# A DLRM tower on one core: unit 2's compares gapped and begun in the Gram, transposes set behind later lookups, eight looked-up fields in the last block

## The chip, the cores and the metric

The kernel runs on one core of one Trainium2 chip. The metric is the device time of one execution in microseconds (us); lower is better. Engines are named as in the profile: PE (TensorE; PEld is its weight load), DVE (VectorE), ACT (ScalarE), POOL (GpSimd), SP (SyncE, which only issues DMAs).

## The reference

For 2048 samples, 26 embedding rows of 128 numbers are fetched from 26 tables, and with a dense row they make 27 vectors. All 351 pairwise dot products and the dense row go through a three-layer perceptron.

```python
e = jnp.stack([tbl_0[ids[:, 0]], tbl_1[ids[:, 1]], ..., tbl_25[ids[:, 25]]], axis=1)
T = jnp.concatenate([dense[:, None, :], embs], axis=1)      # (2048, 27, 128)
Z = jnp.einsum('bnd,bmd->bnm', T, T)
iu0, iu1 = jnp.triu_indices(27, k=1)
z = Z[:, iu0, iu1]                                          # (2048, 351)
h = jnp.concatenate([z, r_dense], axis=1)
h = jnp.maximum(h @ W_top1 + b_top1, 0.0)                   # 479 -> 512
h = jnp.maximum(h @ W_top2 + b_top2, 0.0)                   # 512 -> 256
y = h @ W_top3                                              # 256 -> 1
```

## The kernel before, in words

The batch is cut into eight blocks of 256 samples, each of two halves of 128. Semaphores are placed by hand, and each engine runs its instructions in the order in which its program issues them. Block n goes through these steps:

- **Gathered fields.** POOL fetches 17 fields for each half by one indirect DMA a field (L359), 34 a block and 272 in all. They land in `rows`, which holds one block. PE turns each (`transposes`, L381) into one of two PSUM buffers `turned`, four fields a group (groups 0 to 4, the last of one field). ACT copies the even groups and DVE the odd ones to `fieldsT` (`fields_out`, L547 and L737) in a block's first half; in the second half the parity is the other way. A group's transposes wait until the group two before it, in the same buffer, has been copied out.
- **Looked-up fields.** Nine small tables stay in SBUF as a high and a low part. DVE compares the ids with row numbers (`onehot_half`) and writes a one-hot matrix for a unit of two fields, in two halves of four compares each; `onehot` has two slots, so unit u goes where unit u-2 was. The first half of unit u waits for PE to have used the first half of the last field of unit u-2, the second half until that field is made. PE does 16 matmuls of 256 columns for each field (`onehots`, L394) into one of two `layer` banks; ACT copies it out (L554), and the field two later waits for that. A compare is written either plainly (L727, 128x512) or, for the units that `apart` names, as three rows with a gap between them (L719, 128x513 or 128x258).
- **Gram.** In each half four tiles of eight matmuls (L408) give the dot products, tiles 0 to 3 for the first half of the samples and 4 to 7 for the second. ACT and DVE copy them to `gram` (L596, L782), and nine DMAs of SP for each half (`move_pairs`, L265) lay the pairs out for layer 1. Tiles 4 and on can be copied out only when the first half's DMAs have read `gram`.
- **Layers.** ACT makes the pairs' high part (`pairs_high`, L582), DVE their low part (`pairs_low`, L760). Layer 1 of block n-1 (L427 to L429) stands behind the lookups of block n, layer 2 (L461) behind Gram tile 3 of block n, layer 3 (L469) behind tile 4.

In before, PE's order in a steady block is: Gram tiles 0 to 3 with the second half's transposes between them, layer 2, tile 4, layer 3, tile 5, transposed groups 0 and 1 of the next block, its fields 0 and 1, tiles 6 and 7, groups 2 and 3, field 2, group 4, fields 3 to 8, layer 1. DVE is ahead of PE in the compares by `ahead` halves.

Of the kernel before, what the change touches and what calls it, by code (L numbers as in the profile page):

```python
# [20 lines left out]
ONEHOT_ROWS = P * CHUNKS  # L21


ONEHOTS = (9, 9, 9, 9, 9, 9, 9, 9)

# [4 lines left out]

def apart(n, j):

    return n > 0 and (j < APART_UNITS or UNIT * (j + 1) > ONEHOTS[n])


def unit_row(fields):
# [14 lines left out]
def dlrm_tower(nc, dense, ids, ids_t, gather_tables, onehot_tables, w1, b1, w2, b2, w3, out):  # L53
# [43 lines left out]
    EARLY, EARLY_AT, LAYER3_AT = 2, NG - 2, NH + 1  # L97

    ASIDE = 2
    EARLY_ONEHOTS = [0, 2 + ASIDE] + [2] * (NB - 2)  # L100
# [20 lines left out]
    with ExitStack() as ctx:  # L121
# [147 lines left out]
        LAST_SP = (MOVES[0::2], [MOVES[0], MOVES[3], MOVES[8]])  # L269
        LAST_POOL = (MOVES[1::2], MOVES[4:8])  # L270
        LAST_ACT = ([], MOVES[1:3])
        assert all(len(LAST_SP[h]) + len(LAST_POOL[h]) + len(LAST_ACT[h]) == len(MOVES) for h in range(TB))
        PARTS = [(K1[0], slice(0, TRIO - 1)), (K1[TRIO - 1], slice(TRIO - 1, TRIO))]

        def samples(h):
            return slice(0, BS) if h is None else slice(h * P, (h + 1) * P)

        @block.sync
        def _(eng):
            def load_dense(n):  # L280
                eng.dma_start(denseT[:, :], dense[:, bass.ts(n, BS)]).then_inc(dense_loaded, 16)

            def load_ids(n, k):
                part = IDS_PARTS[k]
                eng.dma_start(ids_all[:, part], ids_t[n:n + 1, part].broadcast_to([P, part.stop - part.start]))\
                   .then_inc(ids_all_loaded[k], 16)

            def load_unit(f):
                whole = unit(f)[0]
                if f < NO:  # L290
                    eng.dma_start(whole, onehot_tables[:, f, :, :]).then_inc(unit_loaded[f], 16)
                else:
                    eng.dma_start(whole, w1[:, f - NO, :]).then_inc(unit_loaded[f], 16)

            eng.dma_start(gather_ids[:, 0:TB, :], ids[:, 0:TB, :]).then_inc(first_ids_loaded, 16)
            load_ids(0, 0)
            load_unit(0)
            load_unit(1)
            eng.dma_start(gather_ids[:, TB:, :], ids[:, TB:, :]).then_inc(other_ids_loaded, 16)
            load_unit(2)  # L300
            load_ids(0, 1)
            load_unit(3)
            load_dense(0)
            for f in range(STAGES, NO):
                eng.wait_ge(lo_made, f - STAGES + 1)
                load_unit(f)
            eng.dma_start(w2_sb[:, :, :], w2.rearrange("(c p) u -> p c u", p=P)).then_inc(weights_loaded, 16)
            eng.dma_start(w3_sb[:, :], w3).then_inc(weights_loaded, 16)
            eng.dma_start(b1_sb[:, :], b1).then_inc(weights_loaded, 16)
            eng.dma_start(b2_sb[:, :], b2).then_inc(weights_loaded, 16)  # L310

            def store_y(n):
                eng.wait_ge(bank_out, NUMBER["layer3", n, 0] + 1)
                eng.dma_start(out[bass.ts(n, BS), :].rearrange("b o -> o b"), y_sb).then_inc(y_stored, 16)

            for n in range(NB - 1):
                eng.wait_ge(onehot_ready, 2 * (UNITS_BEFORE[n] + APART_UNITS))
                load_ids(n + 1, 0)
                eng.wait_ge(onehot_ready, 2 * UNITS_BEFORE[n + 1])
                load_ids(n + 1, 1)  # L320
                if n == 0:
                    eng.wait_ge(lo_made, NO)
                    load_unit(NO)
                    load_unit(NO + 1)
                move_pairs(eng, n, 0, MOVES, pairs_moved[0])
                if n == 0:
                    for f in (NO + 2, NO + 3):
                        eng.wait_ge(lo_made, f - 1)
# [37 lines left out]
        def _(eng):  # L366
# [108 lines left out]
            for n in range(NB):  # L475
# [7 lines left out]
                        onehots(1, EARLY_ONEHOTS[1] + g)  # L483
                        transposes(1, 0, g)
                else:
                    for k in range(max(TG[n] - EARLY, ONEHOTS[n])):
                        if EARLY_ONEHOTS[n] <= k < ONEHOTS[n]:
                            onehots(n, k)
                        if k + EARLY < TG[n]:
                            transposes(n, 0, k + EARLY)  # L490
                if n == 1:
                    eng.wait_ge(weights_loaded, 16 * N_WEIGHTS)
                    eng.wait_ge(lo_made, NU)
                if n > 0:
                    layer1(n - 1)
                transposes(n, 1, 0)
                tile_in_fields(n, 0)
# [12 lines left out]
                else:  # L510
                    for m in range(max(NH, TG[n] - 1)):
                        if m < NH:
                            grams(n, [m])
                        if m < TG[n] - 1:
                            transposes(n, 1, 1 + m)
                if 0 < n < NB - 1:
# [4 lines left out]
                    layer3(n - 1)  # L521
                grams(n, range(LAYER3_AT, EARLY_AT))
                if 0 < n < NB - 1:
                    for g in range(EARLY):
                        transposes(n + 1, 0, g)
                    for f in range(EARLY_ONEHOTS[n + 1]):
                        onehots(n + 1, f)
                grams(n, range(EARLY_AT, NG))
# [11 lines left out]
        def _(eng):  # L540
# [28 lines left out]

            def pairs_high(n, h=None):  # L570
                if last_block(n):
                    eng.wait_ge(pairs_moved[h], 16 * (len(MOVES) * n + len(LAST_SP[h])))
                    eng.wait_ge(pairs_moved_pool[h], 16 * len(LAST_POOL[h]))
                    if LAST_ACT[h]:
                        eng.wait_ge(pairs_moved_act, 16 * len(LAST_ACT[h]))
                else:
                    for half in range(TB):
                        eng.wait_ge(pairs_moved[half], 16 * len(MOVES) * (n + 1))
# [7 lines left out]
            def gram_out(n, m):  # L586
                eng.wait_ge(gram_made, NG * n + m + 1)
                if m == NH and not last_block(n):
                    eng.wait_ge(pairs_moved[0], 16 * len(MOVES) * (n + 1))
# [39 lines left out]
            for n in range(NB):  # L629
# [16 lines left out]
                                split_high(f)  # L646
                    pairs_high(0)
                else:
                    for k in range(max(TG[n] - EARLY, ONEHOTS[n])):
                        if 0 < k < ONEHOTS[n]:  # L650
                            onehots_out(n, k)
                        if k + EARLY < TG[n]:
                            fields_out(n, 0, k + EARLY)
                        if k == ONEHOTS[n] - 4:
# [3 lines left out]
                if n > 0:  # L658
                    for c in range(C1):
                        layer1_out(n - 1, c)  # L660
                fields_out(n, 1, 0)
                if n == 0:
# [4 lines left out]
                    gram_out(0, 2)  # L667
                    set_aside(1)
                    gram_out(0, 3)
                    for g in range(2, TG[0]):  # L670
                        fields_out(0, 1, g)
                    for f in (NO, NO + 1):
                        split_high(f)
                else:
                    for m in range(max(NH, TG[n] - 1)):
                        if m < NH:
                            gram_out(n, m)
                        if m < TG[n] - 1:
                            fields_out(n, 1, 1 + m)
                if 0 < n < NB - 1:  # L680
# [4 lines left out]
                if 0 < n < NB - 1:  # L685
                    for g in range(EARLY):
                        fields_out(n + 1, 0, g)
                for m in range(EARLY_AT, NG):
                    if m == NG - 1 and n < NB - 1:
                        onehots_out(n + 1, 0 if n else ASIDE)  # L690
# [12 lines left out]
        def _(eng):  # L703
            def onehot_half(n, i):
# [17 lines left out]
                    mm.then_inc(onehot_ready, 1)  # L722
                else:
                    for c in range(half * HC, (half + 1) * HC):
                        if n > 0 and j == APART_UNITS and c % HC == HC // 2:
# [46 lines left out]
            def gram_out(n, m):  # L772
                eng.wait_ge(gram_made, NG * n + m + 1)
                if m == NH and not last_block(n):
                    eng.wait_ge(pairs_moved[0], 16 * len(MOVES) * (n + 1))
# [19 lines left out]
            for n in range(NB):  # L795
# [25 lines left out]
                    pairs_low(0)  # L821
                else:
                    dense_field(n)
                    for k in range(max(TG[n] - EARLY, ONEHOTS[n])):
                        if k + ahead < 2 * UNITS[n]:
                            onehot_half(n, k + ahead)
                        if k + EARLY < TG[n]:
                            fields_out(n, 0, k + EARLY)
                    pairs_low(n - 1)
                ahead = 0  # L830
                if not last_block(n):
# [34 lines left out]
                    weighted_h2(n - 1)  # L866
                for m in range(NH, EARLY_AT):
                    gram_out(n, m)
                if n < NB - 1:
                    for g in range(EARLY):  # L870
                        fields_out(n + 1, 0, g)
# [73 lines left out]
```

## Time and profile before

| | us |
|---|---|
| median of 3 runs | 399.98 (399.6 to 400.79) |
| the profiled execution, its time | 400.0 |
| its span, first to last instruction | 398.2 |
| PE busy in the span | 367.1 |

The span is what the profile's rows add up to, and the time of the same execution is 1.8 us longer. Rows of a timeline give the start and the duration in us; of a matmul the end is modelled and overlaps the next one's start, so that the distance between starts is the better measure of what a matmul costs.

### The profile page before, as it was taken

How to read it: one execution, taken by the hardware profiler on the slowest of the kernel's cores; microseconds unless marked ns; L12 is line 12 of the kernel's file. 1: busy time of each engine (PE TensorE's matmuls, PEld its weight loads, DVE VectorE, ACT ScalarE, POOL GpSimd, SP SyncE). 2: the span in 40 equal slices, each digit the busy share in tenths (PEclk: the TensorE clock that was granted, in tenths of full speed). 3: DMA queues.
4: the chain of work that ended last, by engine and by line, in shares of the span. 5: the costliest groups of instructions: out<-in, count | busy, mean ns of one | idle time of the engine just before them, and what ended most of it. 6: DMA issues, size and time to landing. Idle time of an engine off the chain costs nothing.

```text
span 398.2 us, 7863 instructions
## 1 busy us (share of the span) xinstructions
PE 367.1 (92%) x2976; PEld 354.2 (89%) x2976; DVE 244.0 (61%) x502; ACT 177.4 (45%) x390; POOL 278.2 (70%) x287
## 2 busy tenths in 40 slices
PE   0867997979989999999999999999999999999976
PEld 0867996979889999999999999999999999999965
DVE  4999756667249681797349681797349681752420
ACT  3551534625264363544364363544364363544422
POOL 6787778777777777777777777777777777760320
PEclk9998998989999999999999999999999999999989
DMA  7976223342324423252224323262224323220110
GB/s 259 321 256 200 60 70 110 90 159 53 85 57 124 134 58 80 61 189 60 69 68 121 139 56 83 65 192 54 71 66 121 137 58 82 63 58 2 22 20 0
DMA packets 22530, 39.55 MB, mean 99 GB/s; under 512 B 6954, under 2 KB 14415, under 8 KB 22494
## 3 DMA queue, kind: packets, MB, share of 16 engines
q0 software_dynamic: 9184, 18.00, 17.1%
q1 hardware_dynamic: 13170, 21.00, 16.3%
q8 instruction: 24, 0.39, 0.4%
q14 instruction: 12, 0.10, 0.1%
q10 hardware_dynamic: 140, 0.07, 0.1%
HBM read 35.94 MB, written 0.01 MB: 90 GB/s over the span
## 4 chain that ended last, share of the span: by engine, by line
PE 71%; POOL 12%; issue 6%; ACT 5%; DMA 4%; SPq 1%; DVE 0%; ACTq 0%
PE layer L394 28%; PE gram_ps L408 22%; POOL rows L359 12%; PE layer L461 5%; PE turned L381 4%; PE layer L427 3%; PE layer L429 3%; PE layer L428 3%; DMA h<-in_tables 3%; ACT fieldsT L554 2%; ACT gram L596 1%; DMA pairs<-rows 1%; ACT fieldsT L547 1%; PE layer L469 1%; DMA rows<-in_table,gather_ids 1%
## 5 line engine op out<-in xcount | busy, mean ns | idle before, releaser
L359 POOL DMA_INDIRECT rows<-in_table,gather_ids x272 | 271.6, 999 | 84.1 <-issue 80.8
L394 PE MATMUL layer<-onehot,table_hi 128*128 128x256 f32 x576 | 143.0, 289 | 18.4 <-DVE table_lo L787 9.8
L394 PE MATMUL layer<-onehot,table_lo 128*128 128x256 f32 x576 | 140.2, 284 | 0.0
L394 PEld LDWEIGHTS layer<-onehot,table_hi 128*128 128x128 f32 x576 | 110.5, 192 | 21.2 <-issue 18.0
L408 PE MATMUL gram_ps<-fieldsT 128*122 128x104 f32 x1024 | 119.5, 271 | 3.3 <-ACT gram L596 2.0
L408 PEld LDWEIGHTS gram_ps<-fieldsT 128*122 128x122 f32 x1024 | 115.7, 189 | 7.0 <-issue 4.2
L394 PEld LDWEIGHTS layer<-onehot,table_lo 128*128 128x128 f32 x576 | 110.6, 192 | 0.0
L719 DVE TENSOR_SCALAR onehot<-ids_all,row_number 128x513 fp32r<-128x513 int32 (+1 forms) x168 | 97.4, 647 | 4.5 <-PE layer L394 1.8
L596 ACT ACTIVATE gram<-gram_ps 26x208 f32<-26x208 f32 x180 | 60.7, 337 | 69.0 <-PE gram_ps L408 37.7
L554 ACT ACTIVATE fieldsT<-layer 128x256 f32<-128x256 f32 x70 | 43.9, 634 | 66.0 <-PE layer L394 58.8
L727 DVE TENSOR_SCALAR onehot<-ids_all,row_number 128x512 fp32r<-128x512 int32 (+1 forms) x152 | 65.2, 483 | 8.3 <-DMA ids_all<-in_ids_t 3.1
L782 DVE COPY gram<-gram_ps 26x208 f32<-26x208 f32 x60 | 20.5, 358 | 75.7 <-PE gram_ps L408 42.3
L381 PE MATMUL turned<-ident,rows 128*128 128x128 f32 x272 | 42.0, 275 | 1.3 <-DMA rows<-in_table,gather_ids 1.1
L737 DVE COPY fieldsT<-turned 128x512 f32<-128x512 f32 (+1 forms) x40 | 25.9, 648 | 26.3 <-PE turned L381 25.3
L381 PEld LDWEIGHTS turned<-ident,rows 128*128 128x128 f32 x272 | 32.3, 144 | 2.4 <-DMA rows<-in_table,gather_ids 2.4
L461 PE MATMUL layer<-h,w_sb 128*128 128x256 f32 x128 | 28.9, 379 | 0.0
L547 ACT ACTIVATE fieldsT<-turned 128x512 f32<-128x512 f32 (+1 forms) x40 | 27.5, 686 | 2.4 <-PE turned L381 1.7
L427 PE MATMUL layer<-pairs_hi,w_hi 126*128 126x256 f32 (+1 forms) x84 | 24.3, 290 | 2.5 <-DVE pairs L760 2.5
L461 PEld LDWEIGHTS layer<-h,w_sb 128*128 128x128 f32 x128 | 23.7, 190 | 2.9
L605 ACT ACTIVATE h<-layer,b_sb 128x256 f32<-128x256 f32 x28 | 13.3, 475 | 29.0 <-PE layer L429 29.0
L429 PE MATMUL layer<-pairs_hi,w_lo 126*128 126x256 f32 (+1 forms) x84 | 24.2, 288 | 0.0
L428 PE MATMUL layer<-pairs,w_hi 126*128 126x256 f32 (+1 forms) x84 | 24.0, 286 | 0.0
(69 smaller groups left out, 210.4 us busy)
## 6 DMA issues: line engine op xcount, KB each, us to landing
ids_all<-in_ids_t SPq DMA_DIRECT2D x8, 778.5 KB
rows<-in_table,gather_ids POOLq DMA_INDIRECT x272, 2.7
ids_all<-in_ids_t SPq DMA_DIRECT2D x8, 519.0 KB, 4.2
gram<-in_tables SPq DMA_DIRECT2D x7, 512.0 KB, 5.6
h<-in_tables SPq DMA_DIRECT2D x2, 512.0 KB, 7.5
denseT<-in_dense SPq DMA_DIRECT2D x8, 128.0 KB, 2.4
h<-in_w SPq DMA_DIRECT2D x4, 256.0 KB, 3.0
pairs<-gram SPq DMA_DIRECT2D x15, 39.0 KB
```

The costliest lines, as they stand in the source:

```text
L359: eng.indirect_dma_start(rows[:, h, f, :], None, gather_tables[f], bass.IndirectOffsetOnAxis(ap=gather_ids[:, n * TB + h, f:f + 1], axis=0))\
L381: mm = eng.transpose(turned_ps[t % 2][:, at:at + P], rows[:, h, f, :], ident[:, :])
L394: mm = eng.matmul(bank(use)[:, 0:BS], part[:, f, half * HC + c, :], onehot[:, u % RING, half * HC + c, f % UNIT * BS:(f % UNIT + 1) * BS], ...
L408: mm = eng.matmul(gram_ps[m % 2][0:GM, g, 0:QUADS * NI], left, right, start=True, stop=True)
L427: eng.matmul(ps, w_hi, hi, start=(first and k == tiles[0]), stop=False)
L428: eng.matmul(ps, w_hi, lo, start=False, stop=False)
L429: mm = eng.matmul(ps, w_lo, hi, start=False, stop=(last and k == tiles[-1]))
L461: mm = eng.matmul(bank(use)[:, 0:BS], w2_sb[:, k, c * P:(c + 1) * P], h1[:, k, :], start=(k == 0), stop=(k == C1 - 1))
L554: eng.activation(fieldsT[:, :, :, NI - f].rearrange("p (h g) q -> p h q g", g=GR), layer_ps[k % 2][:, 0:BS].rearrange("p (h q g) -> p h q ...
L596: eng.activation(to, of, ACT.Copy).then_inc(gram_out_act, 1)
L719: mm = eng.tensor_scalar(onehot[:, u % RING, c, 0:ROWS_OF * row] .rearrange("p (r s) -> p r s", s=row), indices[:, :, 0:row], row_number[: ...
L727: eng.tensor_scalar(onehot[:, u % RING, c, 0:size], ids_all[:, j * PAIR:j * PAIR + size], row_number[:, c:c + 1], None, ALU.is_equal)
```

## The change

Five things are edited.

1. In the last block eight fields are looked up and 18 gathered instead of nine and 17 (`ONEHOTS`, and with it the number of gathers and transposes: 274 gathers in all).
2. `apart` also names unit 2 from block 2 on: its compares are written with gaps. Its two halves are begun ahead of the copies of Gram tiles 6 and 7 of the block before.
3. Groups 0 and 1 of the next block's transposes leave the Gram. A table, `GROUP_BEHIND`, sets group 0 behind field 0's place in the loop, group 1 behind field 1, group 2 behind field 3, group 3 behind field 4 and group 4 behind field 5. As fields 0 and 1 are made in the Gram, groups 0 and 1 come right behind tile 7.
4. Layer 1 of block 0 moves from ahead of Gram tile 0 of block 1 to behind it.
5. In block 0's first half ACT issues the first two of the nine pair DMAs, SP the other seven.

```diff
-ONEHOTS = (9, 9, 9, 9, 9, 9, 9, 9)
+ONEHOTS = (9, 9, 9, 9, 9, 9, 9, 8)
...
-    return n > 0 and (j < APART_UNITS or UNIT * (j + 1) > ONEHOTS[n])
+    return n > 0 and (j < APART_UNITS or UNIT * (j + 1) > ONEHOTS[n]) or n > 1 and j == APART_UNITS
...
+    GROUP_BEHIND = {0: 0, 1: 1, 3: 2, 4: 3, 5: 4}
+    PAIRS_HIGH_AT = 5
...
+        FIRST_ACT, FIRST_SP = MOVES[:2], MOVES[2:]
...
+        def first_moved(eng, n):
+
+            eng.wait_ge(pairs_moved[0], 16 * (len(MOVES) * (n + 1) - len(FIRST_ACT)))
+            if n == 0:
+                eng.wait_ge(pairs_moved_act, 16 * len(FIRST_ACT))
...
-                move_pairs(eng, n, 0, MOVES, pairs_moved[0])
+                move_pairs(eng, n, 0, MOVES if n else FIRST_SP, pairs_moved[0])
...
-                    for k in range(max(TG[n] - EARLY, ONEHOTS[n])):
-                        if EARLY_ONEHOTS[n] <= k < ONEHOTS[n]:
+                    for k in range(ONEHOTS[n]):
+                        if k >= EARLY_ONEHOTS[n]:
                             onehots(n, k)
-                        if k + EARLY < TG[n]:
-                            transposes(n, 0, k + EARLY)
-                if n == 1:
-                    eng.wait_ge(weights_loaded, 16 * N_WEIGHTS)
-                    eng.wait_ge(lo_made, NU)
-                if n > 0:
+                        if k in GROUP_BEHIND:
+                            transposes(n, 0, GROUP_BEHIND[k])
+                if n > 1:
                     layer1(n - 1)
...
+                        if n == 1 and m == 0:
+                            eng.wait_ge(weights_loaded, 16 * N_WEIGHTS)
+                            eng.wait_ge(lo_made, NU)
+                            layer1(0)
...
                 if 0 < n < NB - 1:
-                    for g in range(EARLY):
-                        transposes(n + 1, 0, g)
                     for f in range(EARLY_ONEHOTS[n + 1]):
                         onehots(n + 1, f)
...
-                    for k in range(max(TG[n] - EARLY, ONEHOTS[n])):
+                    for k in range(ONEHOTS[n]):
                         if k + ahead < 2 * UNITS[n]:
                             onehot_half(n, k + ahead)
-                        if k + EARLY < TG[n]:
-                            fields_out(n, 0, k + EARLY)
+                        if k in GROUP_BEHIND:
+                            fields_out(n, 0, GROUP_BEHIND[k])
                     pairs_low(n - 1)
...
-                if n < NB - 1:
-                    for g in range(EARLY):
-                        fields_out(n + 1, 0, g)
                 for m in range(EARLY_AT, NG):
+                    if 0 < n < NB - 1:
+                        onehot_half(n + 1, ahead)
+                        ahead += 1
                     gram_out(n, m)
```

ACT's loop over `GROUP_BEHIND` is changed in the same way; `pairs_high` stays behind field 5.

The order on DVE at the end of block 2's Gram and in the lookups of block 3, before. `gram<-gram_ps` are the copies of the Gram tiles, `fieldsT<-turned` those of transposed groups, `onehot<-ids_all,row_number` the compares, with 512 ungapped and 513 or 258 gapped; the names behind "waits" are semaphores.

```order
96 L782 COPY gram<-gram_ps 26x26x8 [waits gram_made] x2
97 L743 COPY fieldsT<-denseT 128x2x4x32 [waits gram_made,dense_loaded]
98 L727 TENSOR_SCALAR onehot<-ids_all,row_number 128x512 [waits onehot_half_used,ids_all_loaded1]
99 L727 TENSOR_SCALAR onehot<-ids_all,row_number 128x512 x3
100 L727 TENSOR_SCALAR onehot<-ids_all,row_number 128x512 [waits bank_made,ids_all_loaded1]
101 L727 TENSOR_SCALAR onehot<-ids_all,row_number 128x512 x3
102 L737 COPY fieldsT<-turned 128x4x32x4 [waits turned]
103 L727 TENSOR_SCALAR onehot<-ids_all,row_number 128x512 [waits onehot_half_used,ids_all_loaded1]
104 L727 TENSOR_SCALAR onehot<-ids_all,row_number 128x512 x3
105 L727 TENSOR_SCALAR onehot<-ids_all,row_number 128x512 [waits bank_made,ids_all_loaded1]
106 L727 TENSOR_SCALAR onehot<-ids_all,row_number 128x512 x3
```

The same place on DVE in the changed kernel:

```order
95 L733 TENSOR_SCALAR onehot<-ids_all,row_number 128x513 [waits onehot_half_used,ids_all_loaded1]
96 L733 TENSOR_SCALAR onehot<-ids_all,row_number 128x513 x3
97 L796 COPY gram<-gram_ps 26x26x8 [waits gram_made]
98 L733 TENSOR_SCALAR onehot<-ids_all,row_number 128x513 [waits bank_made,ids_all_loaded1]
99 L733 TENSOR_SCALAR onehot<-ids_all,row_number 128x513 x3
100 L796 COPY gram<-gram_ps 26x26x8 [waits gram_made]
101 L757 COPY fieldsT<-denseT 128x2x4x32 [waits gram_made,dense_loaded]
102 L741 TENSOR_SCALAR onehot<-ids_all,row_number 128x512 [waits onehot_half_used,ids_all_loaded1]
103 L741 TENSOR_SCALAR onehot<-ids_all,row_number 128x512 x3
104 L741 TENSOR_SCALAR onehot<-ids_all,row_number 128x512 [waits bank_made,ids_all_loaded1]
105 L741 TENSOR_SCALAR onehot<-ids_all,row_number 128x512 x3
106 L751 COPY fieldsT<-turned 128x4x32x4 [waits gram_made,turned]
```

Unit 2's compares (98 to 101 before) now stand between the copies of the last two Gram tiles, gapped (95 to 99). Ahead of the first copy of a transposed group of this block's lookups now stand unit 3's two halves (102 to 105), which wait for field 3; before, unit 2's stood there, which wait for field 1. Before, that copy was group 3's (102); now it is group 1's (106).

On PE, the transposes (`turned<-ident,rows`) nearest to the end of field 4's matmuls (`layer<-onehot`) in block 3. Before, the last transposes stand behind field 2 and are of one field:

```order
836 L394 MATMUL layer<-onehot,table_hi 128x256
837 L394 MATMUL layer<-onehot,table_lo 128x256
838 L381 MATMUL turned<-ident,rows 128x128
839 L394 MATMUL layer<-onehot,table_hi 128x256
840 L394 MATMUL layer<-onehot,table_lo 128x256
```

In the changed kernel group 3 of four fields stands between fields 4 and 5:

```order
869 L407 MATMUL layer<-onehot,table_hi 128x256
870 L407 MATMUL layer<-onehot,table_lo 128x256
871 L394 MATMUL turned<-ident,rows 128x128 x4
872 L407 MATMUL layer<-onehot,table_hi 128x256
873 L407 MATMUL layer<-onehot,table_lo 128x256
```

So the last groups of the first half have moved behind later lookups, and group 3, which takes the PSUM buffer of group 1, is followed by the matmuls of field 5.

## Rows read from the trace of the kernel before

**Rows 1.** The page, part 1: busy us, share of the span, instructions.

```profile
PE 367.1 (92%) x2976; PEld 354.2 (89%) x2976; DVE 244.0 (61%) x502; ACT 177.4 (45%) x390; POOL 278.2 (70%) x287
```

**Rows 2.** Stretches: from:to, us, busy us (count) by engine, PEclk, DMA share, GB/s.

```profile
54.00:137.35 83.35, 76.28 (x609) 73.53 (x608) 51.70 (x108) 36.26 (x81) 64.16 (x64) 0.96 0.35 101
...
182.04:226.68 44.64, 44.58 (x374) 43.25 (x373) 29.03 (x60) 20.87 (x47) 33.97 (x36) 1.00 0.33 94
```

**Rows 3.** Timeline of PE, block 3's Gram to layer 1: start, duration, instructions.

```profile
198.04 1.04 PE L381 MATMUL turned<-ident,rows 128*128 128x128 f32 x8
...
202.70 3.56 PE L408 MATMUL gram_ps<-fieldsT 128*122 128x104 f32 x32
206.09 1.04 PE L381 MATMUL turned<-ident,rows 128*128 128x128 f32 x8
...
209.37 0.39 PE L394 MATMUL layer<-onehot,table_hi 128*128 128x256 f32 x1
...
220.80 0.29 PE L427 MATMUL layer<-pairs_hi,w_hi 126*128 126x256 f32 x1
```

**Rows 4.** Timeline of ACT, the same stretch.

```profile
208.09 0.75 ACT L547 ACTIVATE fieldsT<-turned 128x512 f32<-128x512 f32 x1
208.70 1.18 ACT L554 ACTIVATE fieldsT<-layer 128x256 f32<-128x256 f32 x2
```

**Rows 5.** Timeline of PE, fields 5 and 6 of block 1.

```profile
71.51 0.36 PE L394 MATMUL layer<-onehot,table_hi 128*128 128x256 f32 x1
...
73.49 0.60 PE L381 MATMUL turned<-ident,rows 128*128 128x128 f32 x4
73.85 0.37 PE L394 MATMUL layer<-onehot,table_hi 128*128 128x256 f32 x1
```

**Rows 6.** Timeline of PE: waits [idle before <-releaser] and places in blocks 0 to 2.

```profile
24.09 0.35 PE L394 MATMUL layer<-onehot,table_hi 128*128 128x256 f32 x1 [2.15 <-issue]
...
63.06 5.31 PE L408 MATMUL gram_ps<-fieldsT 128*122 128x104 f32 x32 [1.97 <-ACT gram L596]
...
83.29 0.36 PE L427 MATMUL layer<-pairs_hi,w_hi 126*128 126x256 f32 x1 [2.48 <-DVE pairs L760]
...
96.97 0.60 PE L381 MATMUL turned<-ident,rows 128*128 128x128 f32 x4
...
106.75 1.50 PE L381 MATMUL turned<-ident,rows 128*128 128x128 f32 x7
...
117.94 0.33 PE L381 MATMUL turned<-ident,rows 128*128 128x128 f32 x1 [0.91 <-DMA rows<-in_table,gather_ids]
...
131.47 0.29 PE L427 MATMUL layer<-pairs_hi,w_hi 126*128 126x256 f32 x1
```

**Rows 7.** Timeline of POOL: gathers 46, 54, 83, one in block 4, the last.

```profile
65.77 2.02 POOL L359 DMA_INDIRECT rows<-in_table,gather_ids  x1 [0.30 <-issue]
...
78.95 0.95 POOL L359 DMA_INDIRECT rows<-in_table,gather_ids  x1 [0.31 <-issue]
...
115.39 0.94 POOL L359 DMA_INDIRECT rows<-in_table,gather_ids  x1 [0.30 <-issue]
...
214.29 1.26 POOL L359 DMA_INDIRECT rows<-in_table,gather_ids  x1 [0.30 <-issue]
...
356.13 0.94 POOL L359 DMA_INDIRECT rows<-in_table,gather_ids  x1 [0.30 <-issue]
```

**Rows 8.** Timeline of DVE, block 1: unit 4's first half.

```profile
72.81 1.65 DVE L719 TENSOR_SCALAR onehot<-ids_all,row_number 128x258 fp32r<-128x258 int32 x4 [1.79 <-PE layer L394]
```

**Rows 9.** Timeline of DVE, lookups of block 4: compares and the copy.

```profile
207.19 1.94 DVE L727 TENSOR_SCALAR onehot<-ids_all,row_number 128x512 fp32r<-128x512 int32 x4 [0.17 <-issue]
...
211.28 0.73 DVE L737 COPY fieldsT<-turned 128x512 f32<-128x512 f32 x1
211.91 1.66 DVE L727 TENSOR_SCALAR onehot<-ids_all,row_number 128x512 fp32r<-128x512 int32 x4
213.76 1.68 DVE L727 TENSOR_SCALAR onehot<-ids_all,row_number 128x512 fp32r<-128x512 int32 x4 [0.19 <-issue]
```

More of the change, by code:

```diff
@@ L96, in dlrm_tower @@
     LAST_OF_UNIT = [(n, min(UNIT * (u + 1), ONEHOTS[n]) - 1) for n in range(NB) for u in range(UNITS[n])]
-    EARLY, EARLY_AT, LAYER3_AT = 2, NG - 2, NH + 1
+    EARLY_AT, LAYER3_AT = NG - 2, NH + 1
+    GROUP_BEHIND = {0: 0, 1: 1, 3: 2, 4: 3, 5: 4}
+    PAIRS_HIGH_AT = 5
+    assert sorted(GROUP_BEHIND.values()) == list(range(max(TG))) and max(GROUP_BEHIND) < min(ONEHOTS)
     ASIDE = 2
@@ L571, in pairs_high @@
                 if last_block(n):
-                    eng.wait_ge(pairs_moved[h], 16 * (len(MOVES) * n + len(LAST_SP[h])))
+                    first_act = len(FIRST_ACT) if h == 0 else 0
+                    eng.wait_ge(pairs_moved[h], 16 * (len(MOVES) * n - first_act + len(LAST_SP[h])))
                     eng.wait_ge(pairs_moved_pool[h], 16 * len(LAST_POOL[h]))
                     if LAST_ACT[h]:
-                        eng.wait_ge(pairs_moved_act, 16 * len(LAST_ACT[h]))
+                        eng.wait_ge(pairs_moved_act, 16 * (len(FIRST_ACT) + len(LAST_ACT[h])))
                 else:
-                    for half in range(TB):
-                        eng.wait_ge(pairs_moved[half], 16 * len(MOVES) * (n + 1))
+                    first_moved(eng, n)
+                    eng.wait_ge(pairs_moved[1], 16 * len(MOVES) * (n + 1))
                 if n > 0:
@@ L588, in gram_out @@
                 if m == NH and not last_block(n):
-                    eng.wait_ge(pairs_moved[0], 16 * len(MOVES) * (n + 1))
+                    first_moved(eng, n)
                 elif m == 0 and n > 0:
@@ L648, in _ @@
                 else:
-                    for k in range(max(TG[n] - EARLY, ONEHOTS[n])):
-                        if 0 < k < ONEHOTS[n]:
+                    for k in range(ONEHOTS[n]):
+                        if k > 0:
                             onehots_out(n, k)
-                        if k + EARLY < TG[n]:
-                            fields_out(n, 0, k + EARLY)
-                        if k == ONEHOTS[n] - 4:
+                        if k in GROUP_BEHIND:
+                            fields_out(n, 0, GROUP_BEHIND[k])
+                        if k == PAIRS_HIGH_AT:
                             pairs_high(n - 1)
@@ L657, in _ @@
                     eng.wait_ge(weights_loaded, 16 * N_WEIGHTS)
-                if n > 0:
+                if n > 1:
                     for c in range(C1):
@@ L669, in _ @@
                     gram_out(0, 3)
+                    move_pairs(eng, 0, 0, FIRST_ACT, pairs_moved_act)
                     for g in range(2, TG[0]):
@@ L677, in _ @@
                             gram_out(n, m)
+                        if n == 1 and m == 0:
+                            for c in range(C1):
+                                layer1_out(0, c)
                         if m < TG[n] - 1:
@@ L724, in onehot_half @@
                     for c in range(half * HC, (half + 1) * HC):
-                        if n > 0 and j == APART_UNITS and c % HC == HC // 2:
+                        if n == 1 and j == APART_UNITS and c % HC == HC // 2:
                             eng.drain()
@@ L774, in gram_out @@
                 if m == NH and not last_block(n):
-                    eng.wait_ge(pairs_moved[0], 16 * len(MOVES) * (n + 1))
+                    first_moved(eng, n)
                 elif m == 0 and n > 0:
@@ L823, in _ @@
                     dense_field(n)
-                    for k in range(max(TG[n] - EARLY, ONEHOTS[n])):
+                    for k in range(ONEHOTS[n]):
                         if k + ahead < 2 * UNITS[n]:
                             onehot_half(n, k + ahead)
-                        if k + EARLY < TG[n]:
-                            fields_out(n, 0, k + EARLY)
+                        if k in GROUP_BEHIND:
+                            fields_out(n, 0, GROUP_BEHIND[k])
                     pairs_low(n - 1)
@@ L868, in _ @@
                     gram_out(n, m)
-                if n < NB - 1:
-                    for g in range(EARLY):
-                        fields_out(n + 1, 0, g)
                 for m in range(EARLY_AT, NG):
+                    if 0 < n < NB - 1:
+                        onehot_half(n + 1, ahead)
+                        ahead += 1
                     gram_out(n, m)
```

1 line of the change is left out of this document (removed).

## The prediction

> **What bounds the kernel now.** I read the page's busy line first: PE is busy 367.1 of 398.2 us, POOL 278.2, DVE 244.0 [rows 1]. Then stretches, cut where each block's Gram begins. In the block from 182.04 to 226.68 PE is busy 44.58 of 44.64 us at full clock, and the four blocks around it repeat that within 0.05 us; the stretch 54.00 to 137.35 has 76.28 of 83.35 us [rows 2]. So in blocks 3 to 6 only two things can move the end: PE work, and a new wait of PE. Idle time exists only ahead of that.
>
> Next, PE's own waits early on [rows 6]: 1.97 us for the second half of block 0's Gram (behind the nine pair DMAs), 2.48 us for the low part of the pairs ahead of layer 1 of block 0, and 0.91 us for gathered rows. The list of POOL's instructions, counted from the first of 272, gives who gates whom: they run without a break, one each 1.25 us. Gather 83, the last of fields 8 to 15 of block 2's first half, starts at 115.39 and PE's last transpose of that group starts at 117.94, so a gather takes 2.55 us from its start to its use. Gather 54 (field 3 of block 1's second half) starts at 78.95 [rows 7], and is the last that the transposes behind block 0's layer 1 need.
>
> **Steady block: what stands on PE.** I take block 3's Gram and block 4's lookups, and count from G, where the last Gram tiles end and the next transposes start, 206.09 [rows 3]. There the lookup of block 4's field 3 starts at 209.37, so G+3.28, and layer 1 starts at 220.80, G+14.71. What sets G+3.28 is ACT: field 0's copy, Gram tile 7, a transposed group at 208.09, and only at 208.70 field 1, whose bank field 3 needs [rows 4].
>
> The change takes the eight transposes at 198.04 out of the Gram (0.87 us: 0.99 to the second lookup matmul, less the 0.12 of one) and puts the same eight at G'. ACT's order behind them stays field 0, tile 7, a group, field 1, so field 3 still starts at G'+3.28. A lookup with four transposes behind it takes 2.34 us (71.51 to 73.85), and the transposes come 1.98 after the lookup's start [rows 5]; a bare lookup is 1.90 (six in 209.37 to 220.80). So: field 4 at 5.62, group 3 at 7.60, field 5 at 7.96, group 4 (one field) at 9.94, fields 6, 7, 8 from 10.05, layer 1 at 15.77. Against before that is -0.87 + 15.77 - 14.71 = **+0.19 us a block** without any wait: moved work is not free here, but nearly.
>
> **The new wait.** DVE begins unit 2's compares two halves earlier, inside the Gram. Those halves are hidden: DVE is idle for a third of the span [rows 1], and they need only slot 0, free after field 1, which PE now makes ahead of the last two Gram tiles. But now DVE arrives at unit 3 two halves early. Unit 3's first half may be written only when PE has used the first half of field 3, its second when field 3 is made. Behind both, in DVE's queue, stands the copy of transposed group 1; group 3 goes into the same PSUM buffer, so PE's transposes of group 3 wait for this copy, and every lookup of PE behind them. The time: field 3 at G'+3.28. From a lookup's start (71.51) to the compare that waits for its first half (72.81) it is 1.30 us [rows 5, 8], so 4.58. The two ungapped halves start 1.85 us apart and the second takes 1.68 plus 0.11 [rows 9]: the copy starts at 8.22 and, at 0.73, ends at 8.95. PE restarts 0.04 later, 8.99, but was due at 7.60: **a stall of 1.39, say 1.4 us, in each of blocks 2 to 7**. From below it is 1.2 (the halves no slower than 1.66 and a wake-up 0.1 shorter); from above 1.9, if each half takes the 1.94 us of the one at 207.19. Zero would need the two compares within 2.1 us. What is late next: layer 1 at G'+17.16. Unit 4's halves then end near 13.9, before field 8 needs them at 15.3; the pair DMAs are issued when the last tile is out, in the same place as before, so I count no wait for them.
>
> A rule of the skill bears on the gapped compares. First the rows: a gather issued under ungapped compares takes 1.26 us, others 0.94 to 0.95 [rows 7]; if each of six gathers met so loses 0.3, that is 1.9 us of POOL a block at most. PE needs 44.6 a block against 42.5 + 1.9 for 34 gathers, so POOL has room and I count 0. The Trainium skill (SBUF — State Buffer, "SBUF: two separate sides") says that DVE in its two-port mode locks GpSimd out of the shared ports, and then it cannot write descriptors. By that rule gapping two of six ungapped halves would give POOL back up to 0.6 us a block, near 4 us in six blocks, if POOL set the end. The trace agrees with the slowdown, but not that it sets the end.
>
> **Start.** ACT takes two of nine pair DMAs of block 0, first half, so the 1.97 us wait goes at most; the slow clock behind it (32 Gram matmuls in 5.31 us for 3.56 [rows 3, 6]) may go too. Layer 1 of block 0 then stands behind Gram tile 0, and its 2.48 us wait goes. Together up to 6.2 us, but POOL takes it all: gather 54 lets PE go on only at 78.95 + 2.55 = 81.5, then come transposes, tile and layer 1 (5.9, from 220.80 to the cut at 226.68), and gather 66, twelve on at 1.25 to 1.27 and so at 94.0 to 94.2, lets group 3 go at 96.5 to 96.8, where PE already was at 96.97 [rows 6]. So from there on 0. Then the moved transposes help: lookups can start at 106.75 (not behind 1.8 us of transposes and a wait), so G' is 106.75 + 3.81 (two lookups) + 3.39 (the last Gram tiles, 202.70 to 206.09) = 113.95, and the 0.91 wait is gone. Layer 1 starts at 113.95 + 17.16 = 131.11 against 131.47: **-0.36** with block 2's stall in it. If the clock falls once more here, it costs 1.75 (5.31 less 3.56).
>
> **Last block.** One lookup less, -1.90; two transposes more, +0.22; two gathers more on POOL, the last of which land at 356.13 + 2.5 + 2.55 = 361.2 [rows 7]; PE wants that group behind four Gram tiles of 2.1 us each from 360.69 on, near 369. With +0.19 and the stall 1.4: **-0.09**. The tail is untouched.
>
> **Sum.** -0.36 + 4 x (0.19 + 1.4) - 0.09 = +5.9 us. The profiled execution has a span of 398.2 and a time of 400.0, the median is 399.98, so no correction: **405.9 us**. Less than 0.3% (1.2 us) can't be told from no change.
>
> **The rivals.**
> *The stall isn't there* (faster). If DVE's copy comes before G'+7.6, because field 3 is used earlier or the compares overlap it better, only the transposes' gain is left: -1.75 + 4 x 0.19 - 1.49 = -2.5, so 397.5. For it: DVE is idle a third of the time. Against it: strict order on DVE, and 3.6 us of compares in a gap of 3.0. It decides at a copy start of G'+6.9.
> *The clock falls in the stall.* After idle times of 1.97 and 2.48 the granted clock fell to half (1.2 GHz) for a while and cost 1.75 us where I can price it (5.31 for 3.56); after 2.15 at 24.09 it did not [rows 6]. A stall of 1.4 is under all of these, but each fall adds 1.75: with three, 411.
> *The start's gain survives.* That is the case in which POOL sets more of the end than I count. If its early gathers run faster, because the compares that stretch one to 2.02 us at 65.77 [rows 7] fall elsewhere, up to 4 of the 6.2 us stay: 402.
> *Nothing*: the stall is half of mine and the start gives 2: 400 to 401.
>
> **How the numbers follow.** Forecast 0.64 (404 to 408.9), clock 0.11, start 0.08, nothing 0.03, no stall 0.14. The range reaches down over the start's case and up over the clock's, 400.8 to 411, which leaves out the no-stall case and a tail. Faster 0.15 (the no-stall case and a little of the start's), same 0.05, slower 0.80.
>
> **What would show it.** In the profile after: PE idle about 1.4 us, six times, ahead of four transposes, released by DVE's copy of a transposed group; DVE idle 1 to 2 us ahead of the 128x512 compares, released by PE; a period of 46.2 instead of 44.65 us; no 0.91 wait for rows; PE idle near 77 to 81, on gathers. I am wrong if the period stays at 44.8: then the copy was in time. I am wrong in the size if the granted clock dips in those blocks.

## The result: 406.94 us, slower, and the profile after

| | before | after |
|---|---|---|
| median of the runs | 399.79 us (4 runs, 398.76 to 400.79) | 406.94 us (4 runs, 405.87 to 407.85) |
| ratio to before | | 1.0175 (1.0148 to 1.0203) |
| span of the profiled execution | 398.2 us | 405.4 us |

The forecast was 405.9. The ratio's interval lies clear of 1, so the kernel got slower. Ratios here and below leave out executions over 1.5% above the fastest of their kernel: one of before (732.39 us) and two of e6 (400.5 and 400.6 us). The page's busy line of the changed kernel answers to [rows 1]:

```profile
PE 367.3 (91%) x2962; PEld 353.3 (87%) x2962; DVE 250.7 (62%) x494; ACT 174.6 (43%) x389; POOL 280.6 (69%) x289
```

PE's busy time in total has hardly changed (367.3 against 367.1 us): of the 7.2 us by which the span grew, 7.0 are idle time of PE. The stretches (from:to, us, busy us by engine, granted clock, DMA share, GB/s), cut where each block's Gram begins, answer to [rows 2]:

```profile
54.00:137.00 83.00, 74.57 (x607) 71.83 (x607) 53.49 (x108) 35.86 (x82) 64.10 (x63) 0.98 0.35 101
136.93:183.64 46.71, 45.02 (x375) 43.41 (x373) 30.54 (x60) 20.52 (x47) 35.42 (x38) 1.00 0.33 93
183.64:230.08 46.44, 44.87 (x374) 43.37 (x373) 30.69 (x60) 20.51 (x47) 35.47 (x37) 1.00 0.33 92
323.42:368.14 44.72, 43.09 (x360) 41.60 (x358) 22.30 (x44) 19.92 (x46) 28.03 (x29) 1.00 0.22 57
```

The blocks of 46.71 and 46.44 us (the next two have 46.86 and 46.48) hold 45.02 and 44.87 us of PE work, where one of before had 44.64 with 44.58 of work. The last of these stretches, with one lookup less (43.09 us of work), is as long as a block of before, 44.72 us. PE's list of waits says what the idle time waits for (total us, times, longest; the first stands in both kernels, at the start):

```profile
PE layer L407 <- DVE table_lo L801: 9.8, 1, 9.8
PE turned L394 <- DVE fieldsT L751: 9.2, 6, 1.8
...
PE turned L394 <- DMA rows<-in_table,gather_ids: 4.0, 2, 3.5
...
PE gram_ps L421 <- ACT gram L609: 1.6, 1, 1.6
```

The second is new: PE's transposes wait six times for a DVE copy of a transposed group. PE's timeline in block 3's Gram and block 4's lookups shows the place, and answers to [rows 3]:

```profile
206.83 1.03 PE L394 MATMUL turned<-ident,rows 128*128 128x128 f32 x8
...
210.09 0.38 PE L407 MATMUL layer<-onehot,table_hi 128*128 128x256 f32 x1 [0.15 <-ACT fieldsT L566]
...
212.45 0.37 PE L407 MATMUL layer<-onehot,table_hi 128*128 128x256 f32 x1
...
216.04 0.66 PE L394 MATMUL turned<-ident,rows 128*128 128x128 f32 x4 [1.42 <-DVE fieldsT L751]
216.45 0.36 PE L407 MATMUL layer<-onehot,table_hi 128*128 128x256 f32 x1
...
224.20 0.29 PE L440 MATMUL layer<-pairs_hi,w_hi 126*128 126x256 f32 x1
```

From the transposes behind the Gram (206.83) to field 3 (210.09) it is 3.26 us, 3.28 before. Field 4 starts at 212.45, and the four transposes of group 3, due 1.98 later at 214.43, start at 216.04. Layer 1 starts at 224.20, 17.37 behind 206.83; the forecast had 17.16. DVE's timeline there, which answers to [rows 9]:

```profile
208.59 0.44 DVE L757 COPY fieldsT<-denseT 128x256 f32<-128x256 f32 x1
211.41 1.80 DVE L741 TENSOR_SCALAR onehot<-ids_all,row_number 128x512 fp32r<-128x512 int32 x4 [2.38 <-PE layer L407]
213.40 1.67 DVE L741 TENSOR_SCALAR onehot<-ids_all,row_number 128x512 fp32r<-128x512 int32 x4 [0.19 <-issue]
215.26 0.72 DVE L751 COPY fieldsT<-turned 128x512 f32<-128x512 f32 x1 [0.19 <-issue]
217.76 3.21 DVE L733 TENSOR_SCALAR onehot<-ids_all,row_number 128x258 fp32r<-128x258 int32 x8 [1.77 <-PE layer L407]
```

After the dense field DVE stands idle for 2.38 us until PE has used half of field 3 (211.41 is 1.32 after 210.09). Then it does both halves of unit 3, and only then the copy at 215.26, released long before. The chain of work that ended last (start, us, what) runs through just these instructions:

```profile
209.57 0.47 ACT fieldsT L566
210.09 1.23 PE layer L407 x8
211.41 0.49 DVE onehot L741
...
213.21 0.12 issue
213.40 0.49 DVE onehot L741
...
215.07 0.12 issue
215.26 0.73 DVE fieldsT L751
216.04 0.66 PE turned L394 x4
```

Here the way is ACT, field 3, then DVE from 211.41 on, through both halves and the copy, and back to PE. Behind each half 0.19 us pass until DVE's next instruction starts (213.21 to 213.40, 215.07 to 215.26).

### The profile page after: what moved, and what is told of

The parts are those of the page before. It is cut to its first block, busy times and chain, and to the rows that moved or that the text cites. A ratio compares the mean times of both kernels' runs of the same rounds, so it can differ in the third digit from the quotient of the medians.

```text
span 405.4 us, 7801 instructions
## 1 busy us (share of the span) xinstructions
PE 367.3 (91%) x2962; PEld 353.3 (87%) x2962; DVE 250.7 (62%) x494; ACT 174.6 (43%) x389; POOL 280.6 (69%) x289
## 4 chain that ended last, share of the span: by engine, by line
PE 71%; POOL 8%; DVE 6%; issue 6%; ACT 5%; DMA 3%; DVEq 1%; SPq 1%; ACTq 0%
PE layer L407 25%; PE gram_ps L421 24%; POOL rows L372 8%; PE layer L474 6%; PE turned L394 5%; DVE onehot L741 4%; PE layer L440 3%; PE layer L442 3%; PE layer L441 3%; ACT gram L609 1%; DMA gram<-in_tables 1%; ACT fieldsT L566 1%; DVEq L743 1%; ACT fieldsT L559 1%; DVE fieldsT L751 1%
## 5 line engine op out<-in xcount | busy, mean ns | idle before, releaser
L407 PE MATMUL layer<-onehot,table_hi 128*128 128x256 f32 x568 | 144.8, 294 | 16.9 <-DVE table_lo L801 9.8
L733 DVE TENSOR_SCALAR onehot<-ids_all,row_number 128x513 fp32r<-128x513 int32 (+1 forms) x208 | 126.5, 671 | 12.5 <-PE layer L407 12.5
L609 ACT ACTIVATE gram<-gram_ps 26x208 f32<-26x208 f32 x180 | 60.5, 336 | 72.3 <-PE gram_ps L421 37.9
L566 ACT ACTIVATE fieldsT<-layer 128x256 f32<-128x256 f32 x69 | 43.0, 629 | 79.5 <-PE layer L407 74.5
L741 DVE TENSOR_SCALAR onehot<-ids_all,row_number 128x512 fp32r<-128x512 int32 (+1 forms) x104 | 44.4, 486 | 19.8 <-PE layer L407 14.7
L394 PE MATMUL turned<-ident,rows 128*128 128x128 f32 x274 | 43.5, 279 | 13.2 <-DVE fieldsT L751 9.2
L751 DVE COPY fieldsT<-turned 128x512 f32<-128x512 f32 (+2 forms) x40 | 26.0, 651 | 29.3 <-PE turned L394 27.9
L559 ACT ACTIVATE fieldsT<-turned 128x512 f32<-128x512 f32 (+2 forms) x40 | 27.6, 690 | 3.1 <-PE turned L394 2.5
```

Source lines behind the costliest of these rows:

```text
L394: mm = eng.transpose(turned_ps[t % 2][:, at:at + P], rows[:, h, f, :], ident[:, :])
L407: mm = eng.matmul(bank(use)[:, 0:BS], part[:, f, half * HC + c, :], onehot[:, u % RING, half * HC + c, f % UNIT * BS:(f % UNIT + 1) * BS], ...
L566: eng.activation(fieldsT[:, :, :, NI - f].rearrange("p (h g) q -> p h q g", g=GR), layer_ps[k % 2][:, 0:BS].rearrange("p (h q g) -> p h q ...
L609: eng.activation(to, of, ACT.Copy).then_inc(gram_out_act, 1)
L733: mm = eng.tensor_scalar(onehot[:, u % RING, c, 0:ROWS_OF * row] .rearrange("p (r s) -> p r s", s=row), indices[:, :, 0:row], row_number[: ...
```

## The experiments

All of them but two start from the changed kernel. A time is compared with the runs of before on its own chip, so a ratio stands beside it.

**Group 1's copy ahead of unit 3 (e1).**

```diff
                     dense_field(n)
+                    fields_out(n, 0, 1)
                     for k in range(ONEHOTS[n]):
...
-                        if k in GROUP_BEHIND:
+                        if k in GROUP_BEHIND and k != 1:
```

> DVE copies transposed group 1 ahead of unit 3's first half, in blocks 2 to 7; nothing else differs from the changed kernel. Theory (the copy is queued behind two halves that wait for field 3): PE's six waits of 1.4 to 1.85 us ahead of group 3 go, 9.2 us of waits, and the time falls from 406.9 to about 397.5, with a period of 44.8 us. Rival (another wait takes its place: unit 3's compares, the pairs' low part or a bank are late next): the period stays above 45.5 and the time above 401.

Measured 396.01 us, ratio 0.9906 (0.9878 to 0.9934). DVE, between block 3's Gram and the lookups of block 4:

```profile
206.23 0.45 DVE L757 COPY fieldsT<-denseT 128x256 f32<-128x256 f32 x1
206.85 0.73 DVE L751 COPY fieldsT<-turned 128x512 f32<-128x512 f32 x1 [0.17 <-issue]
209.06 1.80 DVE L741 TENSOR_SCALAR onehot<-ids_all,row_number 128x512 fp32r<-128x512 int32 x4 [1.48 <-PE layer L407]
211.05 1.68 DVE L741 TENSOR_SCALAR onehot<-ids_all,row_number 128x512 fp32r<-128x512 int32 x4 [0.19 <-issue]
```

PE there:

```profile
210.09 0.36 PE L407 MATMUL layer<-onehot,table_hi 128*128 128x256 f32 x1
...
212.09 0.60 PE L394 MATMUL turned<-ident,rows 128*128 128x128 f32 x4
212.44 0.36 PE L407 MATMUL layer<-onehot,table_hi 128*128 128x256 f32 x1
```

The copy lies in time that DVE had idle anyway, the wait has gone from PE's list in all six places, and four blocks take 179.49 us against 186.49: the wait cost 1.75 us a block. The same compares still wait for field 3. In these blocks nothing took its place. The kernel is now faster than before.

**The copy between the two halves (e2).** The same line, placed ahead of the second half.

> Group 1's copy stands between unit 3's two halves instead of ahead of both. Theory: it starts one half (1.85 us) sooner, ends at about G'+7.2 where PE wants it at G'+7.6, so the wait is just gone and the time is that of the copy ahead of both, about 397.5. If only part of a half is hidden, 0.2 us a block stays, 399. Rival (the wait is not the queue's but the pace of DVE as a whole): the time stays within 2 us of 406.9.

Measured 396.74 us, ratio 0.9915 (0.9883 to 0.9948): as good as ahead of both within the intervals, so one half less ahead of the copy (the halves start 1.99 us apart) was enough, and the wait is one of order on the queue and not of DVE's pace.

**The compares alone, in the kernel before (e3).**

```diff
-    return n > 0 and (j < APART_UNITS or UNIT * (j + 1) > ONEHOTS[n])
+    return n > 0 and (j < APART_UNITS or UNIT * (j + 1) > ONEHOTS[n]) or n > 1 and j == APART_UNITS
...
                 for m in range(EARLY_AT, NG):
+                    if 0 < n < NB - 1:
+                        onehot_half(n + 1, ahead)
+                        ahead += 1
                     gram_out(n, m)
```

As in the changed kernel, a drain that stood in the middle of each ungapped half of unit 2 goes with the gaps, in blocks 2 to 7.

> The kernel before with one part of the change alone: unit 2's compares gapped and begun ahead of the copies of Gram tiles 6 and 7. Transposes stand where they stood. Theory (the compares cost nothing by themselves, only what they queue ahead of): group 3's copy is now behind unit 3's halves too, but what needs it comes 10 us later, so the time is that of before, 399.8 within 0.3%. Rival (gapped compares or late Gram copies cost PE time, or POOL's quicker gathers give some): a time off by over 2 us, either way.

Measured 399.58 us, ratio 0.9998 (0.9979 to 1.0018): nothing. Its steady blocks take 44.64 to 44.68 us, as before.

**The order alone (e4).** The changed kernel with these same lines taken out.

> The changed kernel without that part: unit 2's compares ungapped and begun behind the Gram, as before, all other edits kept. Theory: the copy of group 1 then stands behind unit 2's halves, which wait for nothing late; it ends at about G'+5.9, before PE wants it at G'+7.6, so the stall is gone and the time is about 397.5. Rival (the moved transposes alone make the wait): the time stays above 403.

Measured 396.37 us, ratio 0.9915 (0.989 to 0.9941). No wait for DVE's copy is left, and the four blocks take 179.89 us, 0.3 a block more than before. The eight fields and the start's edits are in this run too, so that its 3.4 us below before are not the order's. Neither the early compares nor the order makes the stall by itself, and the 10 us stand between them: the early compares bring DVE to unit 3 too soon, and the moved transposes make PE need the copy behind it.

**Nine looked-up fields in the last block again (e5, on e1).**

> The kernel with group 1's copy ahead of both halves (396.0 us), with nine looked-up fields in the last block again. Theory: one lookup more on PE (+1.90), two transposes less (-0.22): 397.7. Rival (the tail or POOL's end decides the last block): within 0.5 us of 396.0.

Measured 400.8 us, ratio 1.0014 (0.999 to 1.0038), with runs from 399.1 to 402.5. The last block, from Gram to Gram, took 44.80 us against 43.02, so 1.78 for the forecast 1.68. The time missed its forecast of 397.7 by 3.1 us. The profile of this run is longer by another 1.8 us in the tail: TensorE's granted clock fell to its lower level (1.2 GHz) in the last block's layer 1 in this one, and not in e1's. See the last section. With that the edit is worth about 1.8 us in the block that it changes. Why the medians lie 4.6 us apart (by the ratios; e1 ran on another chip) stays open: the traces are of two executions of 18.

**The start undone (e6, on e1).** Layer 1 of block 0 ahead of Gram tile 0 again, and no pair DMA on ACT.

```diff
-        FIRST_ACT, FIRST_SP = MOVES[:2], MOVES[2:]
+        FIRST_ACT, FIRST_SP = MOVES[:0], MOVES
...
-                if n > 1:
+                if n == 1:
+                    eng.wait_ge(weights_loaded, 16 * N_WEIGHTS)
+                    eng.wait_ge(lo_made, NU)
+                if n > 0:
                     layer1(n - 1)
...
```

> The same base, with layer 1 of block 0 ahead of the Gram again and all nine first pair DMAs on SP. Theory (POOL's gathers set when block 1's Gram gets on, so that these two edits only trade one wait of PE for another): 396.0, within 1 us. Rival (the start's gain survives): 2 to 4 us slower, 398 to 400.

Measured 395.65 us over all six executions, ratio 0.9863 (0.9831 to 0.9895): not slower, and in its profile the transposes ahead of block 2's Gram start at 134.82, against 136.09 in e1. The start's two edits give nothing here; they trade a 2.48 us wait for one of 3.46 on rows.

**ACT copies field 1 first (e7, on e1).**

```diff
+                    onehots_out(n, 1)
                     for k in range(ONEHOTS[n]):
-                        if k > 0:
+                        if k > 1:
                             onehots_out(n, k)
```

> The same base; ACT copies field 1 out ahead of transposed group 0, so that field 3's bank is free 0.75 us sooner. Theory (this copy is all that field 3 waits for): the steady period falls from 44.84 by 0.45 to 44.4 us, six times, so about 393.5. Rival (group 0's copy or unit 3's compares are late next, or ACT isn't what it waits for): no change, 396.0.

Measured 394.04 us, ratio 0.9837 (0.981 to 0.9863). ACT's order is now, after the last Gram tile's copy:

```profile
204.86 1.06 ACT L609 ACTIVATE gram<-gram_ps 26x208 f32<-26x208 f32 x3
205.95 0.63 ACT L566 ACTIVATE fieldsT<-layer 128x256 f32<-128x256 f32 x1
206.36 0.79 ACT L559 ACTIVATE fieldsT<-turned 128x512 f32<-128x512 f32 x1
```

Field 1 (205.95) goes out ahead of the group, field 3 no longer waits, and the period is 44.37 to 44.45 us for 44.79 to 44.84.

**POOL freed early (e8, on e7).** All compares of block 1 are gapped too.

```diff
-    return n > 0 and (j < APART_UNITS or UNIT * (j + 1) > ONEHOTS[n]) or n > 1 and j == APART_UNITS
+    return n > 0 and (j <= APART_UNITS or UNIT * (j + 1) > ONEHOTS[n]) or n == 1
```

> The kernel with ACT's field 1 first, and every compare of block 1 gapped. Theory (POOL bounds blocks 0 to 2, and plain compares there hold its gathers up to 2.0 and 2.4 us): the gathers between 59 and 71 us take 0.95 us, POOL is 1.5 to 2.5 us earlier, PE's 3.45 us wait for rows at 81.9 shrinks by as much and the time falls by 1 to 2.5 us from the other's. Rival (gapped compares, 0.84 us longer a half, delay the Gram copies or lookups more than POOL gains): same or slower.

Measured 393.13 us, ratio 0.981 (0.978 to 0.984). POOL's gathers in the kernel it starts from:

```profile
61.72 0.96 POOL L372 DMA_INDIRECT rows<-in_table,gather_ids  x1 [0.30 <-issue]
62.98 2.04 POOL L372 DMA_INDIRECT rows<-in_table,gather_ids  x1 [0.30 <-issue]
65.33 2.45 POOL L372 DMA_INDIRECT rows<-in_table,gather_ids  x1 [0.30 <-issue]
```

and with gapped compares in block 1:

```profile
61.47 0.94 POOL L372 DMA_INDIRECT rows<-in_table,gather_ids  x1 [0.30 <-issue]
62.72 0.95 POOL L372 DMA_INDIRECT rows<-in_table,gather_ids  x1 [0.30 <-issue]
63.97 0.94 POOL L372 DMA_INDIRECT rows<-in_table,gather_ids  x1 [0.30 <-issue]
```

The gathers of 2.04 and 2.45 us are gone. POOL is some 4.0 us earlier by gather 66, counted from 0, which starts at 91.62 instead of 95.62. PE's long waits for rows were, in the one and in the other:

```profile
80.23 0.48 PE L394 MATMUL turned<-ident,rows 128*128 128x128 f32 x1 [5.30 <-DMA rows<-in_table,gather_ids]
```

```profile
81.37 0.80 PE L394 MATMUL turned<-ident,rows 128*128 128x128 f32 x2 [3.79 <-DMA rows<-in_table,gather_ids]
```

These are not the same rows: the first is the last of group 3, the second field 2 of the second half. So their difference is no measure. The transposes ahead of block 2's Gram are one: they start at 133.98 instead of 136.04. In the kernel it starts from, the chain of work runs through POOL's gathers up to 95.62, so POOL did bound the start, and of the 4.0 us given to it 2.1 came out on PE. What holds PE now stands in the chain of e8:

```profile
74.00 7.33 DMA rows<-in_table,gather_ids
...
81.37 0.80 PE turned L394 x2
```

The gather that starts at 74.00 is used 7.33 us later, where one needed 2.55 in the kernel before [rows 6, 7]. SP issues the loads of the other ids (`ids_all`, 1.3 MB) at 74.24, and from 76 to 80 us the DMA engines are busy for 0.92 to 1.01 of the time. That these loads hold up the gather is my reading; no run moves them.

The medians differ by 0.9 us and the spans of the two profiles by 0.6: in e8's profile the tail had the lower clock (1.5 us), in e7's it had not.

**The start undone, with POOL freed (e9, on e8).** The edit of e6.

> The kernel with POOL freed early (393.1 us), and the start's two edits undone (layer 1 of block 0 ahead of the Gram, nine first pair DMAs on SP). With POOL bound they were worth nothing; now POOL is some 2 us earlier. Theory (POOL still sets it): 393 within 1 us. Rival (with POOL freed the start's waits of 1.97 and 2.48 us count): 1 to 3 us slower, 394 to 396.

Measured 392.89 us, ratio 0.9839 (0.9807 to 0.987), the same as e8 (0.978 to 0.984) within the intervals; the transposes ahead of block 2's Gram start at 134.87 against 133.98. The time is as expected, but not for the reason given: in this trace no gather is in the chain of work from 57 to 112 us. It runs through the pair DMAs, a wait of 1.87 us for them, Gram tiles of 5.31 us and the wait of 2.48 for the pairs' low part. So POOL doesn't set the start here; the start's own waits do, and in e8 PE waits for the gather of 74.00 instead. The start's edits bring nothing clear of the noise in either case.

**The transposes in their old places (e10).** The kernel before with the compares of e3 and e8, the eight fields and ACT's field 1 first.

> The kernel before, transposes and the start in their old places, with the eight fields in the last block, the gapped compares in block 1 and from unit 2 on begun in the Gram, and ACT's field 1 first. It tells what moving the transposes is worth. Theory (0.19 us a block lost, and block 2's waits for rows gained, of which POOL's freeing leaves 1 us or less): a steady period of 44.65 less 0.34 = 44.3 against 44.4, so 393 to 394, the same within 1 us. Rival (the moved transposes are what the gain rests on): 396 or more.

Measured 394.76 us, ratio 0.9886 (0.9862 to 0.991), and a period of 44.68 to 44.73 us, not 44.3. ACT here also has field 1 first:

```profile
204.53 1.06 ACT L596 ACTIVATE gram<-gram_ps 26x208 f32<-26x208 f32 x3
205.62 0.63 ACT L554 ACTIVATE fieldsT<-layer 128x256 f32<-128x256 f32 x1
206.03 0.79 ACT L547 ACTIVATE fieldsT<-turned 128x512 f32<-128x512 f32 x1
```

but group 4, of one field, stands right behind field 2 and needs group 2's PSUM buffer. On PE:

```profile
206.87 0.33 PE L381 MATMUL turned<-ident,rows 128*128 128x128 f32 x1
```

It starts at 206.87, 0.05 after the group's copy ends at 206.82. In the old order the reordering on ACT trades one wait for another. Moving the transposes behind later fields is what lets it pay. Against e9, which has the same start and a period of 44.36 to 44.43 us, that is 0.3 us in each of six blocks, and 1.9 us between the medians (the intervals of the ratios just touch). The forecast of 44.3 missed this wait.

## Which steps of the prediction held, and which were off

- **The new wait** was right in place, cause and count: six times, on group 3, behind unit 3's halves. It goes when the copy alone is moved ahead of them (e1, e2), and it needs both the early compares and the moved transposes (e3, e4).
- **Its size** is the term that was too small, and the step that was off: 1.39 us forecast, 1.75 measured as the difference of four blocks between the changed kernel and e1 (idle shown 1.42 to 1.85). The copy started 5.17 us behind field 3 where I had 4.94. I took the second half's end plus 0.11 for the copy's start; the row shows 0.19. The halves started 1.99 apart, not 1.85, and group 3's transposes cost 0.05 more after a wait. In the four blocks the wait is 1.57 on average, 0.15 more than in the one shown. This makes 4 x 0.36 = 1.4 us of the 1.5 us by which the blocks were longer than forecast (7.83 for 6.36).
- **The moved transposes** at 0.19 us a block were right: e1's four blocks took 179.49 against 178.66 before, 0.21 each.
- **The start**, -0.36: layer 1 of block 1 began at 131.05 against 131.47, -0.42. That POOL takes the gain was right: the chain of work of the changed kernel runs through POOL's gathers from 56 to 94.29 us, e6 gives the start's edits back without loss, and e8 frees POOL and gains. The wait for the pair DMAs only went from 1.97 to 1.58 us. The rows after show 3.45 us on rows instead:

```profile
81.89 1.15 PE L394 MATMUL turned<-ident,rows 128*128 128x128 f32 x4 [3.45 <-DMA rows<-in_table,gather_ids]
82.83 3.15 PE L421 MATMUL gram_ps<-fieldsT 128*122 128x104 f32 x16
...
96.81 0.33 PE L394 MATMUL turned<-ident,rows 128*128 128x128 f32 x1 [0.52 <-DMA rows<-in_table,gather_ids]
```

  That this wait ended near the 81.5 of the forecast is in part luck. It names the gather of the fourth field and 2.55 us from start to use; PE in fact waited for the first field of the group, whose gather started at 74.56 and landed 7.2 us later, under the same loads of ids (DMA share 0.99 from 78 to 80 us).
- **The last block**, -0.09: 44.72 against 44.67, +0.05. The stall's excess stands in it too, against the edit of the last block, which gave 1.78 for 1.68 (e5).
- **The tail**, 0: 37.4 us after the last Gram's start for 37.7. Both profiles have the lower clock in it.
- **The sum**: -0.42 + 7.83 + 0.05 - 0.26 = 7.2 us of span, for 5.9 forecast.
- **The rival without the stall** said 397.5; e1 gave 396.0 (0.9906), of which its profile puts 1.6 us down to a tail at full clock. It would have decided at a copy start of G'+6.9, and e1's came at G'+2.4.
- **The rule on the shared ports** changed nothing in the sum, as POOL had room in the blocks from 2 on (e3: nothing). Where POOL was the bound, gapping took the gathers of 2.04 and 2.45 us to 0.95. The Trainium skill (SBUF — State Buffer, "SBUF: two separate sides") has GpSimd locked out of the shared ports, and so kept from writing descriptors, while DVE is in its two-port mode. The times of e8's gathers agree; which mode a compare ran in, no trace shows.
- **The clock** did not fall in any of the six stalls of 1.42 to 1.85 us; that rival did not occur.

## What to carry to other kernels

Each engine here does its instructions in the order of its program, so work that is begun early brings everything behind it to its own waits early as well. When an instruction is pulled forward, look at the first wait that now comes earlier, and at what is queued behind that wait: a short copy with nothing to wait for belongs ahead of it. Two edits that are each nearly free can be dear together (here 0.0 and 0.3 us a block alone, 2.0 together), so measure each of them alone and both.

## What the runs showed of the hardware

The granted clock does not follow from a wait's length alone. Before and after had the same wait of 2.15 and 2.14 us near 24 us; before stayed at full clock there (2.4 GHz), and in the changed kernel the clock fell to its lower level. The row is PE's in the changed kernel, [rows 6] has that of before; then come the stretch of before and that of the changed kernel (PEclk is the third number from the right):

```profile
24.05 0.55 PE L407 MATMUL layer<-onehot,table_hi 128*128 128x256 f32 x1 [2.14 <-issue]
```

```profile
24.00:28.00 4.00, 3.92 (x33) 3.95 (x34) 3.81 (x8) 1.50 (x2) 3.38 (x3) 1.00 0.77 235
```

```profile
24.00:28.00 4.00, 3.95 (x21) 3.98 (x21) 3.81 (x8) 0.28 (x1) 3.39 (x3) 0.57 0.77 230
```

The same happened in the tail, behind a wait of 1.75 us for the pairs in the changed kernel

```profile
387.00:397.00 10.00, 7.78 (x43) 6.89 (x43) 2.00 (x6) 3.50 (x9) 1.14 (x3) 0.83 0.09 21
```

and behind one of 1.87 us in e1, where it stayed at full clock:

```profile
378.00:388.00 10.00, 7.67 (x55) 6.75 (x54) 2.00 (x6) 4.13 (x11) 0.80 (x2) 1.00 0.08 20
```

The tail took 37.4 us in the one and 36.1 in the other. Over the twelve profiled executions it took 35.9 to 36.1 us in seven, where the clock stayed up (waits of 1.71 to 1.94 us), and 37.4 to 37.9 in five, where it fell (waits of 1.75 to 2.24). So a difference of 1.3 to 2.0 us between two profiles of this kernel may be no more than that, and has to be taken out by stretches before a step is judged.
